# Another order of weighings, first gate and first value at the head of each step of a cross-attention and FFN kernel

**Profiler page.** The page is one execution under the profiler, slowest core; times in us unless marked ns, Lnnn a source line. Parts: engine busy times, 40 slices in busy tenths (PEclk is TensorE's granted clock), DMA queues, the critical chain, the costliest instruction groups (busy, mean ns, idle before and its releaser), DMA issues.

```text
span 324.7 us, 11647 instructions
## 1 busy us (share of the span) xinstructions
PE 275.4 (85%) x4555; PEld 208.8 (64%) x4578; DVE 263.6 (81%) x716; ACT 257.6 (79%) x336; POOL 196.3 (60%) x378
## 2 busy tenths in 40 slices
PE   0858957899699999999999989997999698688583
PEld 0846845678466875788577866785778476555342
DVE  2644995979599969998899889995999399959983
ACT  3666666887779998999889998997899779747573
POOL 6135395797697667766776678765947553561500
PEclk9985985999999999999999999999999999979979
DMA  7991104007000430043003310222002100200011
GB/s 249 264 315 60 44 27 131 2 0 218 15 2 17 148 100 0 11 119 109 19 0 98 107 53 0 63 84 83 2 17 99 53 2 16 67 21 2 16 34 50
DMA packets 19715, 22.06 MB, mean 68 GB/s; under 512 B 2144, under 2 KB 17632, under 8 KB 19424
## 3 DMA queue, kind: packets, MB, share of 16 engines
q1 hardware_dynamic: 18704, 21.06, 20.7%
q10 hardware_dynamic: 976, 0.53, 0.6%
HBM read 17.39 MB, written 4.19 MB: 66 GB/s over the span
## 4 chain that ended last, share of the span: by engine, by line
PE 62%; DVE 20%; issue 9%; ACT 7%; DMA 1%; POOL 1%; DVEq 0%; ACTq 0%; POOLq 0%; SPq 0%
PE bank L592 16%; PE gv_ps L747 11%; PE bank L680 7%; PE ffn_ps L774 7%; PE bank L706 7%; DVE wraw L1312 4%; PE ffn_ps L766 4%; PE gv_ps L653 4%; DVE hmax L1319 3%; DVE stat L1181 2%; PE ffn_ps L721 2%; ACT h8T L1017 1%; PE bank L582 1%; DVE z_t L1275 1%; PE gv_ps L582 1%
## 5 line engine op out<-in xcount | busy, mean ns | idle before, releaser
L747 PE MATMUL gv_ps<-w_gv,z8T 128*128 128x512 bf16 x233 | 62.0, 387 | 7.1 <-DVE wraw L1312 3.0
L1003 ACT ACTIVATE sg<-gv_ps,cg 128x1024 f32<-128x1024 f32 x32 | 35.7, 1115 | 18.8 <-PE gv_ps L747 18.8
L1012 ACT ACTIVATE h<-wraw,hq 128x1024 int16<-128x1024 f32 x32 | 36.7, 1146 | 12.0 <-DVE hq L1331 11.8
L1312 DVE SCALAR_TENSOR_TENSOR wraw<-gv_ps,cg,sg 128x1024 f32<-128x1024 f32 x32 | 40.9, 1277 | 3.6 <-ACT sg L1003 2.8
L747 PEld LDWEIGHTS gv_ps<-w_gv,z8T 128*128 128x128 bf16 x256 | 22.6, 99 | 26.7 <-DVE wraw L1312 4.4
L1319 DVE TENSOR_REDUCE hmax<-wraw 128x1 f32<-128x1024 f32 x32 | 38.7, 1209 | 0.4
L680 PE MATMUL bank<-v_bd,probs 128*32 128x34 f32 x2048 | 26.9, 206 | 13.9 <-issue 7.8
L291 POOL TENSOR_TENSOR xhT_low<-xhT,xhT_high 128x512 fp32r<-128x512 f32 (+1 forms) x16 | 19.4, 1234 | 29.2 <-ACT xhT_high L938 29.2
L680 PEld LDWEIGHTS bank<-v_bd,probs 128*32 128x32 f32 x2048 | 23.1, 117 | 20.9 <-issue 15.1
L987 ACT ACTIVATE probs<-gv_ps 128x1024 f32<-128x1024 f32 x32 | 31.8, 1025 | 2.8 <-PE gv_ps L653 2.6
L706 PE MATMUL bank<-w_o,avT 128*128 128x256 f32 x128 | 32.3, 398 | 1.7 <-ACT avT L1023 1.7
(11 more groups left out here) (139 smaller groups left out, 725.8 us busy)
## 6 DMA issues: line engine op xcount, KB each, us to landing
y_out<-wraw SPq DMA_DIRECT2D x30, 128.0 KB, 1.7
x_t<-x SPq DMA_DIRECT2D x7, 512.0 KB, 4.0
ctx_t<-ctxT SPq DMA_DIRECT2D x14, 256.0 KB, 3.6
xb<-x SPq DMA_DIRECT2D x7, 512.0 KB, 4.5
wraw<-wgvT SPq DMA_DIRECT2D x2, 1024.0 KB, 8.0
wraw<-woutT SPq DMA_DIRECT2D x1, 1024.0 KB, 9.5
x_t<-x SPq DMA_DIRECT2D x2, 256.0 KB, 2.7
ctx_t<-ctxT SPq DMA_DIRECT2D x4, 128.0 KB, 3.4
```

The lines of the kernel that those rows point to most:

```text
L747: mm = nc.tensor.matmul(gv_ps[:, part, half, :], z8T[:, i, t * P:(t + 1) * P], w_gv8[:, i, at:at + GROUP], start=i == 0, stop=i == KC - 1)
L1003: nc.scalar.activation(sg[:, t % 2, :], gv_ps[:, 1, :, :].rearrange("p a n -> p (a n)"), ACT.Silu, scale=cg[:, t:t + 1]).then_inc(silu_rea ...
L1012: nc.scalar.activation(h8[:, t % 2, :], h_t[:, t % 2, :], ACT.Copy, scale=hq[:, t % 2:t % 2 + 1]).then_inc(h8_ready, 1)
L1312: nc.vector.scalar_tensor_tensor(out=h_t[:, b, :], in0=gv_ps[:, 0, :, :].rearrange("p a n -> p (a n)"), scalar=cg[:, t:t + 1], in1=sg[:, b ...
```

**Starting point.**

| | before |
|---|---|
| time, median of 3 | 326.02 us (322.68 to 326.43) |
| profiled execution | 326.45 us, span 324.7 us |
| mean granted TensorE clock | 0.958 |
| busy share | TensorE matmuls 85%, VectorE 81%, ScalarE 79%, GpSimd 60% |
| chain that ended last | TensorE 62%, VectorE 20%, issue 9%, ScalarE 7% |
| weigh (L680) | 26.9 us busy in matmuls, 2048 of them |
| gate and value (L747) | 62.0 us busy in matmuls |

**Task.**

```python
q, k, v = proj(layernorm(x), Wq, bq), proj(ctx, Wk, bk), proj(ctx, Wv, bv)
scores = clip(q @ k.T / 4, -50, 50);  scores = where(attend, scores, -50)
probs = softmax(scores) ; probs = probs / (probs.sum(-1) + 1e-8)
delta = rs * ((probs @ v) @ Wo.T + bo)
x = x + layernorm(delta) * gamma + beta
h = rmsnorm(layernorm(x)) * norm_w
value, gate = split(bitlinear(h, w_gv))          # 2 x 1024
h = value * silu(gate)
x = x + layernorm(x) + bitlinear(h, w_out)       # output, [64, 64, 256]
```

**Modification.** In the step function of TensorE alone, the first gate moves ahead of the weighing of tile 2, and the first value ahead of the weighing of tile 3. All other engines keep their order, and the work is the same.

```diff
                 if not first_group(f):
                     z_turn(f)
                 att(weigh, 1)
+                feed(gate, 0)
                 att(weigh, 2)
-                feed(gate, 0)
+                feed(value, 0)
                 att(weigh, 3)
-                feed(value, 0)
                 att(av_turn, 0)
                 feed(gate, 1)
                 att(av_turn, 1)
```

**Effect.** Slower: a run takes 2.2% more time than it did.

| | before | after |
|---|---|---|
| time, median | 325.3 us (322.68 to 326.43, 4 runs) | 332.61 us (331.7 to 334.43, 4 runs) |
| profiled span | 324.7 us | 329.9 us |
| mean granted TensorE clock | 0.958 | 0.969 |
| one step in the middle, z_turn of step 4 to that of step 5 | 33.51 us | 35.16 us |

The ratio is 1.0223, with an interval of 1.0182 to 1.0264: the kernel became slower by about 7.3 us. The two profiled executions differ by less, 5.2 us of span: the one of the kernel after is the shortest of its four, the one of the kernel before the longest.

What follows compares the result with a forecast made beforehand. Bound where changed by TensorE and a loop through in-order VectorE: third weighing, hidden, second value. Steady steps 4.1 us, three stalled heads 1.8, first step about 0.4: sum 6.3, from 326.0 to 332.3 us, range 328.5 to 335.5.

Steps and rivals of the forecast that it cites:

- The time, 332.3 us, and slower: Whole kernel: from 326.0 to 332.3 us; chances 0.47 slower by over 2%, 0.50 within 2%, 0.03 faster by over 2%.
- A steady step pays 1.35 us: Third weighing in three steady steps ends 1.35 us later: 0.45 uncovered wait for z8T's copy, 0.9 value; 4.1 us in all.
- The earlier gate buys nothing: First gate on TensorE: ending it earlier gains nothing, since the Silu table load holds its reader.
- The heads of steps 2, 6 and 7 pay 0.6 us each, since gate and value hide part of the stalls: Three heads with 1.1 to 1.8 us issue stalls inside weighings: gate or value between hides part; 1.8 us paid in all.
- The first step pays 0.4 us: First step, with two tiles to feed: pays about 0.4 us for the new order.
- The strongest way to the other side: the stalls shrink by a microsecond or more each: Issue stalls of three heads: thinner instruction stream leaves time to catch up, returning some 5 us, giving about 327.5 us.
- dense on TensorE to the end of the step: Behind the second value in a steady step: TensorE's chain runs without gaps, so a later third weighing lengthens the whole step.

**Why the prediction was right on the time and off in its parts.**

The main cause, shown by runs: the new order ends the second and the third weighing later, VectorE, which works in order, has to wait for them, and behind the first hidden tile neither VectorE nor TensorE has slack to make that up. In a steady step the third weighing ended 1.66 us later behind z_turn's end (4.79 in place of 3.13 us), hidden of the first tile started 1.67 us later and the step was 1.65 us longer (35.16 in place of 33.51). The three steady steps make 5.0 of the 5.2 us between the two profiled spans. With the weighing times left as they are in the changed kernel and 1.4 us of VectorE's statistics moved into its wait for the second weighing, the kernel took 326.7 us, a ratio of 0.9995 (0.9959 to 1.0031) to the kernel before measured beside it; without that move it took 332.61 us, a ratio of 1.0223. The move does not undo the order's cost, it fills part of the wait: the same move with TensorE's old order gave 322.08 us, and a steady step there was 1.0 to 1.3 us shorter than with the new one.

- *The time, 332.3 us, and slower.* Measured 332.61 us, ratio 1.0223 (1.0182 to 1.0264). The prediction named the right path: third weighing, VectorE in its order, hidden, second value. It put about even chances on more and on less than 2%, and the interval leaves that open as well. That the sum came so close is in part luck, as its parts erred in both directions.
- *A steady step pays 1.35 us.* Mis-sized; it was 1.65 us. The term that failed is the gate's start: the prediction let gate follow on the end of the copy of z8T (153.48) and saw the second weighing as covering 0.45 us of the wait. In both traces the first weight load of the gate starts 0.22 us behind the copy's end (153.48 to 153.70 before, 155.84 to 156.06 after), and the gate ends 2.42 us behind z_turn's end, with two weighings ahead of it or with one. So the second weighing had cost nothing at all, and behind the gate it costs its whole 0.7 us. The value's part was 0.97 us (0.16 us of issue and 0.81), predicted 0.9. With the gate moved alone hidden came 0.77 us later and the kernel took 329.63 us; with the value moved alone 0.86 us later and 329.44 us. Three steady steps paid 5.0 us, predicted 4.1.
- *The earlier gate buys nothing.* This held. Silu starts 3.24 us behind the start of z_turn in both traces, right behind the load of its table, which takes 1.28 us. The Trainium skill, "ScalarE: Activation LUTs", section "What ACT_TABLE_LOAD costs", gives about 1283 ns for such a load, and the trace agrees. The gate doesn't even end earlier.
- *The heads of steps 2, 6 and 7 pay 0.6 us each, since gate and value hide part of the stalls.* Near in sum, not part by part. In the two traces step 2 paid 0.85 us, step 6 paid 0.02 and step 7 gained 0.51. Step 6 came out even only since its head had stalled for 1.80 us in the profiled execution of the kernel before; a kernel with the same TensorE program did not stall there. Two kernels that both have the statistics in VectorE's wait, and no stall in step 6, show its price: hidden started 5.91 us behind z_turn with the new TensorE order and 4.65 with the old. With that 1.3 I estimate the three heads at 0.85 + 1.3 - 0.5, about 1.6 us, against 1.8 predicted. The 0.85 of step 2 is not shown to be the order's: in the kernel with the new order in steps 1, 6 and 7 alone, hidden of step 2 started 9.26 us behind z_turn with the old order, later than the 9.00 of the changed kernel.
- *The first step pays 0.4 us.* It was 0.78 us in the two traces, and there is no wait for the copy in that head. This is not settled either: a kernel with the same TensorE order in that step took 2.1 us more for it than the changed kernel, at a lower granted clock.
- *The strongest way to the other side: the stalls shrink by a microsecond or more each.* Only that of step 7 did: its second stall fell from 1.47 to 0.28 us, and in step 2 the second fell from 0.94 to 0.27. Here the runs bear out that work between the weighings hides part of a stall: in step 7 the second stall was 1.31 to 1.73 us in the three kernels whose value stands behind the third weighing, and under 0.3 us in the five with the value ahead of it. The first stalls did not shrink (step 7: 1.18 and 1.16 us; step 2: 1.08 and then 1.61), and where nothing stalls, nothing is given back. The 327.5 us named for this way is 5 us off the sum, which gives 327.3: still above the kernel before, so it would have been within 2% and not faster.

What "dense on TensorE to the end of the step" left out: VectorE is as tight. When hidden was taken ahead of the third weighing's share, the second value came back to 7.40 us behind z_turn (8.73 in the changed kernel, 7.06 before), and yet a step took 34.9 to 35.1 us (35.16 and 33.5), as VectorE was then the chain from the first hidden tile up to the last turn of the hidden tiles. Two engines stand close behind each other there, and a delay that is taken from one shows on the other. How much of the 1.65 us each would cost if the other were free was not measured.

**To carry to other kernels.**

Before two pieces of work change places on an engine, look at what the one that moves stood in: a weighing that lay wholly in another engine's copy cost nothing, and costs its full length once it is put behind what waits for the copy. An engine that works in order, 30.2 us busy of a step of 33.5, pays for each result that reaches it late; work of it that is not urgent (here 1.4 us of statistics) belongs into the wait, and in the kernel before that move alone gave 1.5%. A stall that stands in one profile is evidence of one execution: see whether a second program with the same stream has it, before its loss or gain is put down to a change.

**What the runs showed of the hardware.**

- *The stalls stand a fixed count of instructions apart, in either order.* TensorE in the timelines, head of step 7, kernel before and kernel after:

```profile
254.85 0.93 PE L680 MATMUL bank<-v_bd,probs 128*32 128x34 f32 x76 [1.18 <-issue]
255.94 0.81 PE L747 MATMUL gv_ps<-w_gv,z8T 128*128 128x512 bf16 x3 [0.16 <-DVE av L1226]
256.68 0.62 PE L680 MATMUL bank<-v_bd,probs 128*32 128x34 f32 x47
258.76 0.35 PE L680 MATMUL bank<-v_bd,probs 128*32 128x34 f32 x17 [1.47 <-issue]
```

```profile
260.55 0.32 PE L680 MATMUL bank<-v_bd,probs 128*32 128x34 f32 x12 [1.16 <-issue]
261.04 0.81 PE L747 MATMUL gv_ps<-w_gv,z8T 128*128 128x512 bf16 x3 [0.16 <-issue]
261.78 0.77 PE L680 MATMUL bank<-v_bd,probs 128*32 128x34 f32 x64
262.70 0.81 PE L747 MATMUL gv_ps<-w_gv,z8T 128*128 128x512 bf16 x3 [0.16 <-issue]
263.44 0.59 PE L680 MATMUL bank<-v_bd,probs 128*32 128x34 f32 x43
264.32 0.39 PE L680 MATMUL bank<-v_bd,probs 128*32 128x34 f32 x21 [0.28 <-issue]
```

  Between the two stalls lie 76 + 4 + 47 = 127 matmuls before and 12 + 4 + 64 + 4 + 43 = 127 after (a gate or a value has four, of which three are recorded), each with a weight load, so 254 of these instructions in both orders. In step 2 it is 125 matmuls in both. From the end of the first stall to the end of the second it took 3.91 us before and 3.77 us after, though 0.9 us more of matmul time lay between: the second stall takes up what the work does not fill. The Trainium skill, "Runtime: NRT & Kernel Launch", section "Instruction fetch mechanics", tells of a refill in blocks of 256 instructions. The counts here, 250 and 254 of matmuls and weight loads alone, come near it. The same section calls the cost of crossing a block mostly hidden, and stalls of up to 1.8 us stand in these traces. That the stalls are such refills is read from the counts and was not tried by itself.
- *One stall, one execution.* The 1.80 us in the head of step 6 stood in the trace of the kernel before and in none of the seven others, one of which had the same TensorE program.
- *The clock in step 1 differs from run to run.* In the stretch 48 to 56 us the granted clock was 0.51 in the kernel before and 0.61 after; with the new order in the written-out steps alone it was 0.50. So nearly the whole stretch stood at the lower level of 1.2 GHz in two of them, and part of it at 2.4 GHz in the kernel after. In all three TensorE had sat idle for 2.9 to 3.0 us just before the weighing of tile 0 that stands ahead of the step. In the kernel with a clock of 0.50 a weighing of step 1 took 1.14 us in place of 0.77 and step 1 took 36.55 us, against 34.43 in the changed kernel. So step 1 is not compared by single traces to better than 2 us.
